# Tokens on the partitions for scores and probabilities, and the order of VectorE's evictions and maxima

### What does this kernel compute?

```python
# B=8, NQ=64, NKV=1601, 16 heads of 32; x is (8, 64, 512), context (8, 1601, 384)
q = layernorm(x) @ Wq.T + bq
k = context @ Wk.T + bk
v = context @ Wv.T + bv
attn = einsum('bihd,bjhd->bhij', q, k) * SCALE        # heads split off first
attn = softmax(attn, axis=-1)
out = einsum('bhij,bjhd->bihd', attn, v)
x = x + out.reshape(B, NQ, 512) @ Wo.T + bo
x = x + linear_attention(layernorm(x))                # elu+1 features
x = x + mixture_of_experts(x)                         # 8 experts, top 2
```

### What does the change do?

Scores are made with tokens on the partitions: 13 tiles of 124 tokens, each with 64 queries of one head as the moving side, over 96 contraction rows in which the three products of high and low parts are stacked. Keys are evicted into a staging buffer and stacked by DMA, queries likewise. The maximum of a query is now taken in stages: VectorE over the 13 tiles, a TensorE transpose, VectorE over the 124 rows, a TensorE matmul that spreads the row of maxima over the partitions, and ScalarE's copy of it. VectorE subtracts it from the scores, and ScalarE takes the exponential in SBUF. The probabilities need no transpose. Their high and low parts lie side by side as one stationary operand, so the output's low part comes on partitions 64 to 127, which ScalarE copies down. In VectorE's list, a step's last value eviction stands ahead of the next step's `tile_maxima`. ScalarE makes the context's high part in place of VectorE, and the loops over batch items are unrolled.

```diff
+            v0, v1 = (("v", hf) + v for v in VJOBS[2 * r:2 * r + 2])
+            return [v0, ("k", 2 * hf + r // 2, 2 * (r % 2)), ("k", 2 * hf + r // 2, 2 * (r % 2) + 1), v1]
...
-        LAG = 2
+        TURN, ROW, EXP = ("turn", 0), ("row", 0), ("exp", 0)
+
+        def plan_of(g, final):
+
+
+            jobs, pv = jobs_of(g, final), ("pv", g)
+            if final and g == NP - 1:
+                return jobs + [pv]
+            if len(jobs) == 2:
+                return jobs[:1] + [TURN] + jobs[1:] + [ROW, pv, EXP]
+            if len(jobs) == 3:
+                return jobs[:1] + [TURN] + jobs[1:2] + [ROW] + jobs[2:] + [EXP, pv]
+            at = {4: 1, 7: 3}[len(jobs)]
+            return jobs[:at] + [TURN] + jobs[at:at + 1] + [ROW] + jobs[at + 1:at + 2] + [EXP, pv] + jobs[at + 2:]
 
         def order_of(g, final):
 
-
-            jobs = jobs_of(g, final)
-            before = [("pv", g - 1)] if g else []
-            return jobs[:LAG] + before + jobs[LAG:] + ([("pv", g)] if g == NP - 1 else [])
+            return [job for job in plan_of(g, final) if job not in (TURN, ROW, EXP)]
...
+        def stack_keys(sp, i, g, made):
+
+            q, half = chunk_of(i, g), g % 2
+            sp.wait_ge(ring_free, made)
+            if q >= 2:
+                sp.wait_ge(s_full, 2 * q - 2)
+            for a in range(4):
+                for part, hl in enumerate((0, 1, 0)):
+                    sp.dma_start(k3[32 * part:32 * part + 32, 4 * (q % 2) + a, 2 * CH * half:2 * CH * (half + 1)],
+                                 kst[32 * a:32 * a + 32, hl, half, :]).then_inc(k3_in[half][a // 2], 16)
...
-        def pair_low(pool, n, first=False):
+        def pair_of(n):
+
+            return probs2[0:TK, n % 2].rearrange("p (x q) -> p x q", q=64)
+
+        def pair_low(pool, n):
 
             pool.wait_ge(p_hi_ok, n)
-            if not first:
-                pool.wait_ge(pt_lo_in, n * 16 - 16)
-            else:
-                pool.wait_ge(pads_ok, 2)
-            nc.gpsimd.tensor_tensor(p_lo[:, 0:TP], probs[:], p_hi[:, 0:TP], ALU.subtract).then_inc(p_lo_ok, 1)
+            nc.gpsimd.tensor_tensor(p_lo, pair_of(n), p_hi, ALU.subtract).then_inc(p_lo_ok, 1)
...
-        def pair_scores(g, par, n):
-
-            for i, q in enumerate((qcur_hi, qcur_lo)):
-                mm = nc.tensor.matmul(scores[:, n, 0:CH], q[:, par, g, :], kx[:, g, n * CH:(n + 1) * CH],
-                                      start=i == 0, stop=i == 1)
-            return mm
+        def pair_scores(pe, b, g):
+
+            q = 4 * b + g // 2
+            for half in range(2):
+                pe.wait_ge(k3_in[half][g % 2], 96 * (q + 1))
+            if g == 0:
+                pe.wait_ge(q_in, 192 * (b + 1))
+            for t in range(NT):
+                for s in range(2):
+                    mm = nc.tensor.matmul(st[:, t * P + 64 * s:t * P + 64 * s + 64],
+                                          k3[0:96, 4 * (q % 2) + 2 * (g % 2) + s, t * TK:(t + 1) * TK],
+                                          q3[0:96, b % 2, 2 * g + s, :], start=True, stop=True)
+            mm.then_inc(s_full, 1)
+
+        def turn_maxima(pe, n):
+
+            pe.wait_ge(tile_mx_ok, n)
+            nc.tensor.transpose(turned, tile_mx[0:TK, :], ident[0:TK, 0:TK]).then_inc(turned_ok, 1)
+
+        def maxima_row(pe, n):
+
+            pe.wait_ge(mx_ok, n)
+            nc.tensor.matmul(row_mx, mx[:, 0:1].to_broadcast([P, TK]), ident, start=True, stop=True).then_inc(row_full, 1)
 
         def pair_values(g, bank):
 
             for t in range(NT):
-                w = P if t < NT - 1 else LAST
-                for a in (0, 1) if t == 0 else (1, 0):
-                    pt, f = (pt_hi[:, g % 2], slice(0, 4 * HD + 1)) if a == 0 else (pt_lo[:, g % 2], slice(2 * HD, 4 * HD + 1))
-                    mm = nc.tensor.matmul(bank[:, f], pt[0:w, t, :], vx[0:w, t, g, f],
-                                          start=t == 0 and a == 0, stop=t == NT - 1 and a == 0)
+                w = TK if t < NT - 1 else LAST
+                for s in range(2):
+                    mm = nc.tensor.matmul(head_of(bank, s), pp[0:w, 2 * t + s].rearrange("p a q -> p (a q)"),
+                                          vx[0:w, t, g, VH * s:VH * s + 2 * HD + 1], start=t == 0 and s == 0, stop=t == NT - 1 and s == 1)
...
-                    nxt_par, nxt_g = (par, g + 1) if g < NP - 1 else (1 - par, 0)
-                    more = not (final and g == NP - 1)
-                    pe.wait_ge(exp_ok, i * NP + (g + 1))
-                    if g == NP - 1 and more:
-                        pe.wait_ge(q_ok, i + 2)
-                    if more:
-                        for m in range(NCH):
-                            mm = pair_scores(nxt_g, nxt_par, m)
-                        mm.then_inc(s_full, 1)
+                    pe.wait_ge(diff_ok, i * NP + (g + 1))
+                    if g < NP - 1:
+                        pair_scores(pe, i, g + 1)
+                    elif not final:
+                        pair_scores(pe, i + 1, 0)
                     if g == 4 and not final:
                         pe.wait_ge(ctx_lo_ok, i * KC + 2 * KC - 1)
-                    for job in order_of(g, final):
+                    for job in plan_of(g, final):
+                        if job == TURN:
+                            turn_maxima(pe, i * NP + (g + 2))
+                        elif job == ROW:
+                            maxima_row(pe, i * NP + (g + 2))
+                        if job in (TURN, ROW, EXP):
+                            continue
                         pe.wait_ge(ring_free, n0 + (n - RING + 1))
                         if job[0] == "pv":
-                            pe.wait_ge(pt_hi_in, i * (16 * NP) + 16 * (job[1] + 1))
-                            pe.wait_ge(pt_lo_in, i * (16 * NP) + 16 * (job[1] + 1))
+                            pe.wait_ge(p_hi_ok, i * NP + (g + 1))
+                            pe.wait_ge(p_lo_ok, i * NP + (g + 1))
                             mm = pair_values(job[1], ring[:, n % RING, :])
...
+                return nc.scalar.activation(kst[:, 0, n // 2, n % 2 * CH:(n % 2 + 1) * CH], ring[:, bank, 0:CH],
+                                            ACT.Identity, bias=bqk[:, 1, c:c + 1])
...
+        def low_rows(act, done, bank):
+
+            act.wait_ge(ring_free, done)
+            nc.scalar.copy(low_half, heads_of(bank)[64:128, :, HD:2 * HD + 1]).then_inc(low_half_ok, 1)
+
+        def keys_staged(act, i, g):
+
+            q = chunk_of(i, g)
+            if q:
+                for pair in range(2):
+                    act.wait_ge(k3_in[g % 2][pair], 96 * q)
...
+        def row_kept(act, n):
+
+            act.wait_ge(row_full, n)
+            if n > 1:
+                act.wait_ge(diff_ok, n - 1)
+            nc.scalar.copy(mx_row[0:TK, :], row_mx).then_inc(mx_row_ok, 1)
+
+        def ctx_high(act, k, par, landed):
+            act.wait_ge(raw_in[k], landed)
+            nc.scalar.copy(ctx_hi[:, par, k, :], raw[:, k, :]).then_inc(ctx_hi_ok, 1)
+
+        def pair_high(act, n):
 
             act.wait_ge(exp_ok, n)
-            if first:
-                act.wait_ge(pads_ok, 2)
-            else:
-                act.wait_ge(pt_hi_in, n * 16 - 16)
-            nc.scalar.copy(p_hi[:, 0:TP], probs[:]).then_inc(p_hi_ok, 1)
-
-        def exponentials(act, par, n, first=False):
-            if not first:
-                act.wait_ge(p_lo_ok, n - 1)
-            act.wait_ge(s_max, n)
-            nc.scalar.activation(probs[:].rearrange("p (a b) -> p a b", a=NCH), scores[:, :, 0:CH], ACT.Exp,
-                                 bias=nmx[:, par:par + 1], scale=SCALE / (WS * WS)).then_inc(exp_ok, 1)
+            nc.scalar.copy(p_hi, pair_of(n)).then_inc(p_hi_ok, 1)
+
+        def exponentials(act, n):
+            act.wait_ge(diff_ok, n)
+            nc.scalar.activation(pair_of(n), pair_of(n), ACT.Exp, scale=SCALE / (WS * WS)).then_inc(exp_ok, 1)
...
+                    plan = [job for job in plan_of(g, final) if job != TURN]
+                    for at_job, job in enumerate(plan):
+                        if ROW in plan[at_job + 1:at_job + 2]:
+                            row_kept(act, i * NP + (g + 2))
+                        if job == ROW:
+                            continue
+                        if job == EXP:
+                            exponentials(act, i * NP + (g + 2))
                         if job[0] == "pv":
+                            act.wait_ge(ring_full, n0 + (n + 1))
+                            low_rows(act, n0 + last, ring[:, n % RING, :])
                             n += 1
+                            last = n
+                        if job == EXP or job[0] == "pv":
+                            if either:
+                                pair_high(act, i * NP + (g + 2))
+                            either = True
                             continue
                         m += 1
                         if job[0] in WITH_HI:
```

(153 more changed lines are left out.)

155 lines of the change are left out of this document (66 added, 89 removed).

### What does the profiler show before the change?

How to read it: one execution, slowest core, us unless ns; L and a number is a source line. 1 busy time by engine, 2 the same in 40 slices (tenths; PEclk the granted TensorE clock), 3 DMA queues, 4 the chain that set the end, 5 groups by cost and what they waited for, 6 DMA issues and landing times.

```text
span 793.9 us, 16320 instructions
## 1 busy us (share of the span) xinstructions
PE 755.6 (95%) x6188; PEld 519.6 (65%) x6188; DVE 621.3 (78%) x1175; ACT 463.8 (58%) x578; POOL 313.7 (40%) x120
## 2 busy tenths in 40 slices
PE   4999999999899999979999999999998879999998
PEld 2567777777577777757777777777775546644443
DVE  7669988988598889858978987899888776774443
ACT  5557776767476677657677767778784532120110
POOL 2316534734363464426534743656334522200000
PEclk9999999999999999999999999999999979998999
DMA  8414686577647765864686487587884521101211
GB/s 313 129 30 93 94 212 110 100 146 165 81 92 171 155 103 109 196 83 88 134 194 101 88 181 157 116 195 146 175 155 92 134 68 54 54 1 57 102 53 53
DMA packets 225533, 94.90 MB, mean 120 GB/s; under 512 B 218664, under 2 KB 218792, under 8 KB 223664
## 3 DMA queue, kind: packets, MB, share of 16 engines
q1 hardware_dynamic: 225456, 93.83, 55.7%
HBM read 38.24 MB, written 1.05 MB: 49 GB/s over the span
## 4 chain that ended last, share of the span: by engine, by line
PE 76%; DVE 14%; issue 4%; ACT 4%; DMA 1%; SPq 0%; POOL 0%; DVEq 0%; ACTq 0%; POOLq 0%
PE banks L287 56%; PE banks L1014 9%; PE banks L1024 7%; DVE mx L1234 3%; DVE kv_mem L1222 2%; DVE kv_mem L1227 1%; PE banks L1039 1%; DVE qcur_hi L1261 1%; ACT kv_mem L1119 1%; DVE kv_mem L273 1%; DMA kv_mem<-in_wq 1%; PE banks L486 1%; PE banks L469 1%; ACT probs L1142 1%; PE banks L408 1%
## 5 line engine op out<-in xcount | busy, mean ns | idle before, releaser
L953 POOL TENSOR_TENSOR p_lo<-probs,p_hi 128x1604 f16<-128x1604 f32 x64 | 206.6, 3228 | 316.0 <-ACT p_hi L1136 264.4
L1119 ACT ACTIVATE kv_mem<-banks,bqk 64x401 f16<-64x401 f32 x256 | 150.5, 588 | 127.2 <-PE banks L287 125.5
L1222 DVE SCALAR_TENSOR_TENSOR kv_mem<-banks,bqk,kv_mem 64x401 f16<-64x401 f32 x256 | 162.8, 636 | 49.1 <-ACT kv_mem L1119 44.6
L287 PE MATMUL banks<-wkv_hi,ctx_hi 128*128 128x256 f16 (+1 forms) x624 | 170.1, 273 | 0.0
L287 PE MATMUL banks<-wkv_hi,ctx_lo 128*128 128x256 f16 (+1 forms) x624 | 170.0, 272 | 0.0
L287 PE MATMUL banks<-wkv_lo,ctx_hi 128*128 128x256 f16 (+1 forms) x624 | 170.0, 272 | 0.0
L287 PE MATMUL banks<-ctx_hi,wkv_hi 128*128 128x401 f16 x384 | 128.7, 335 | 1.8 <-DVE kv_mem L1222 1.7
L287 PE MATMUL banks<-ctx_hi,wkv_lo 128*128 128x401 f16 x384 | 128.1, 334 | 0.0
L287 PE MATMUL banks<-ctx_lo,wkv_hi 128*128 128x401 f16 x384 | 128.1, 334 | 0.0
L1142 ACT ACTIVATE probs<-banks,nmx 128x1604 f32<-128x1604 f32 x64 | 102.2, 1597 | 43.4 <-DVE nmx L1236 39.7
L1234 DVE TENSOR_REDUCE mx<-banks 128x1 f32<-128x1604 f32 x64 | 116.5, 1820 | 11.6 <-PE banks L1014 11.4
(11 more groups left out here) (157 smaller groups left out, 1029.5 us busy)
## 6 DMA issues: line engine op xcount, KB each, us to landing
ctx_raw<-in_ctxt SPq DMA_DIRECT2D x24, 802.0 KB, 5.4
ctx_raw<-in_we SPq DMA_DIRECT2D x8, 1024.0 KB, 4.9
xs<-in_x SPq DMA_DIRECT2D x4, 256.0 KB, 4.4
kv_mem<-in_wq SPq DMA_DIRECT2D x1, 1024.0 KB, 7.3
pt_hi<-p_hi SPq DMA_TRANSPOSE x64, 4.0
pt_lo<-p_lo SPq DMA_TRANSPOSE x64, 3.9
ctx_raw<-in_wop SPq DMA_DIRECT2D x1, 1024.0 KB, 5.1
ctx_raw<-in_wk SPq DMA_DIRECT2D x1, 1024.0 KB, 7.7
```

Of the source, the lines that this page charges most:

```text
L287: mm = nc.tensor.matmul(dst, (lh, ll)[a], (rh, rl)[b], start=first and i == 0, stop=last and i == n - 1)
L953: nc.gpsimd.tensor_tensor(p_lo[:, 0:TP], probs[:], p_hi[:, 0:TP], ALU.subtract).then_inc(p_lo_ok, 1)
L1119: a = nc.scalar.activation(kx[r, 2 * c + i, n * CH:(n + 1) * CH], ring[r, bank, 0:CH], ACT.Identity, bias=bqk[r, 1, c:c + 1])
L1222: d = nc.vector.scalar_tensor_tensor(kx[o, 2 * c + i, t], ring[r, bank, 0:CH], bqk[r, 1, c:c + 1], kx[r, 2 * c + i, t], ALU.add, ALU.subtract)
```

### How long did it take before?

| what | value |
|---|---|
| time, median of 2 runs | 793.15 us (791.37 to 794.94) |
| the profiled execution's own time | 795.71 us |
| its span | 793.9 us |
| busy: TensorE, VectorE, ScalarE, GpSimd | 755.6, 621.3, 463.8, 313.7 us |
| chain that ended last: TensorE, VectorE, issue, ScalarE | 76%, 14%, 4%, 4% |
| TensorE busy in 450 to 520 us, granted clock | 69.99 of 70 us, 1.00 |
| TensorE busy in 310 to 380 us, granted clock | 65.82 of 70 us, 0.98 |
| DMA queue 1: packets, share of 16 engines | 225456, 55.7% |

### What happened to the run time?

The kernel now needs 14.0% more time.

The kernel takes 904.75 us (904.12 to 905.38, 2 runs) against 793.15 us before. The ratio is 1.140, with a 95% interval from 1.133 to 1.147. The profiled execution's span is 902.3 us at a mean granted clock of 0.972; before it was 793.9 us at 0.983.

A forecast was written before the change was run, and what follows sets the result against it. A serial ring across engines was to bind at about 10.8 us per step against 9.06 before; 63 intervals add 110 us to 793, giving 903 us, 8 times in 10 between 868 and 940 us.

The forecast's parts named there:

- Less TensorE work per step: In the repeated steps, fewer columns were to save a few tenths of a microsecond of TensorE per step.
- The sum of the ring: From one pair's maximum to the next across engines, links were to sum to about 10.8 us per step.
- The turn and the second maximum: TensorE turning the maxima and VectorE reducing them, both in the serial ring, were estimated at 0.5 us.
- The row and its copy: The matmul spreading the row of maxima and its copy, in the serial ring, were estimated at 0.7 us.
- The fp16 copy and the maximum over the tiles: Links of the serial ring, put at 1.6 us on ScalarE and 1.89 us on VectorE.
- the start and the tail: The parts outside the 63 intervals between maxima were to hardly change.
- GpSimd beside the ring: GpSimd's 3.2 us subtraction was to stay outside the ring, its result being needed only in the following step.
- The loop returns: Unrolling was to save the returns of the loop, some 10 us in all.
- The other side: Last value eviction not held behind fp16 copy: ring loses some 3 us, TensorE binds at 8.5 us, about 758 us.

### Why was the prediction right, and which steps of it missed?

**The main cause.** The change closes a serial ring across four engines, and each step takes once around it: 10.36 us, or 10.84 us where the last value job of a step has two tiles of 124 tokens. A step before, with the same value and key matmuls, had been 8.53 us of unbroken TensorE work. The ring is subtraction 1.90, exponential 1.59, copy of the low output rows 0.21, fp16 copy of the probabilities 1.48, the last value eviction on ScalarE 0.38 and on VectorE 0.42, maximum over the tiles 1.81, transpose 0.33, nine key matmuls 1.54, row matmul 0.23 and its copy 0.28 us, and some 0.2 us of hand-overs. TensorE stands still for 1.64 us of each such step. The mean step grew from 9.06 to 10.66 us, which over 63 steps is 100.5 us of the 108.4 us by which the profiled span grew.

**That it is a ring was shown.** Doubling the score matmuls (1.45 us more TensorE work per step) left three steps in four at 10.36 us. Moving one instruction at a time shortened the step by about what the sum of the remaining links gives: the maximum ahead of the last value eviction on VectorE gave 9.30 us (9.1 summed) and 874.5 us in all; the value eviction ahead of the fp16 copy on ScalarE gave 9.64 us (9.5) and 874.1 us; the key matmuls ahead of the transpose gave 9.54 us (9.1) and 891.8 us.

**Less TensorE work per step: a miss, in sign.** The prediction said that TensorE would save a few tenths of a microsecond per step by fewer columns. Its work grew from 8.53 to 8.72 us. The product with the values did fall, from 1.14 to 0.82 us. The scores, at half the columns, rose from 1.36 to 1.45 us, and the transpose and the row brought 0.38 us. The number of moving columns doesn't price these matmuls; their spacing does, and the weight loads suggest why. Loads in the kernel after (busy us, mean ns):

```profile
L1053 PEld LDWEIGHTS banks<-q,kv_mem 96*124 96x124 f16 x884 | 54.4, 137 | 1.5 <-issue 1.5
...
L1073 PEld LDWEIGHTS banks<-kv_mem,pp 124*128 124x128 f16 x815 | 29.8, 97 | 5.0
```

A load of 124 columns takes 137 ns and one of 128 columns 97 ns. The number of rows is not the reason: with all 128 rows a load of 124 columns takes 135 ns, and with 113 rows one of 128 columns takes 98 ns. The 26 score matmuls with the first kind stand 1.45 / 26 = 56 ns apart, the 26 of the product with the second kind 0.82 / 26 = 32 ns, at 64 and 65 moving columns. The Trainium skill, in "TensorE: Matmul & The Clock Gate", section "Weight-path perf modes", says that the fast weight load is on when the number of weights is 128 and the type is not fp32. The trace's load times agree: 97 ns with 128 fp16 columns, 135 to 137 ns with 124, and 138 ns with 128 fp32 columns (the load for the transpose). That the slower load is what spreads the score matmuls is likely but not shown, as a padded tile of 128 columns was not tried.

**The sum of the ring: right in mechanism, 0.4 us too long per regular step.** 10.8 us stood against 10.36. The turn and the second maximum were put at 0.5 us; only the transpose's 0.33 us is in the ring, as the maximum's 0.29 us runs beside the key matmuls. The row and its copy were put at 0.7 us and took 0.51. The fp16 copy and the maximum over the tiles count 0.12 and 0.08 us less than put. TensorE was to be idle for around 2 us, and was for 1.64.

**The number owes something to luck.** The two-tile steps at 10.84 us and a few steps of 12 us and over, neither of which the sum had, brought the mean back to 671.3 / 63 = 10.66 us. That is still 63 x (10.8 - 10.66) = 9 us below the sum, and the start and the tail, which were to hardly change, grew by 4.2 and 3.7 us. So 903 us against the measured 904.75 us is in part terms that cancelled.

**GpSimd beside the ring: right.** Its subtraction takes 3.34 us and does not appear in the chain of a step.

**The loop returns: right.** Some 10 us were to be saved by unrolling the loops. Before, the two steps with a return of the loop took 14.96 and 14.79 us, where the same step of the other batch items took 9.4 to 9.5 us; that is 11 us. After, steps at these places take 10.36 us as all others. The gain is inside the means of 9.06 and 10.66 us.

**The other side was priced wrong.** If the last value eviction were not held behind the copy, the prediction had TensorE bind at 8.5 us per step and 758 us in all. The two changes of order that did this, one on VectorE and one on ScalarE, both took 874 us. Two things had been left out. A second ring lies just inside the first, through VectorE's 1.05 us of work on the pair's output, at 9.3 to 9.6 us. And SyncE's queue has 12 key copies per step at 0.63 us each, 7.6 us, and once per batch item 12 query copies between them, 8.6 us in the place looked at. There TensorE stood still for 1.78 us for its keys, and its granted clock then fell from 1.00 to 0.50 for a time. With the maximum moved, leaving out every third key copy (part of the scores' correction term) brought 874.5 down to 839.2 us. In the kernel as it was changed the queue is mostly hidden, as the ring gives it 10.36 us per step.

**What stays open.** The best time of the new layout was 839.2 us, 1.060 (1.055 to 1.064) of before, with the maximum moved and every third key copy left out, which also changes what is computed. All three changes of order together, with the same copies left out, took 858.8 us, since they closed another ring. Whether the layout can be faster than 793 us in some order was not shown. TensorE's own work, 8.97 us in the mean of one- and two-tile steps against a mean step of 9.06 us before with the loop returns in it, speaks against much of a gain.

### What carries over to other kernels?

Write down each engine's list for one step and follow one value around until it comes back to the same instruction of the next step. The step is at least the longer of that loop and of the fullest engine's work (here 10.17 us of links and 0.19 us of hand-overs against 8.72 us), and an instruction whose result the loop doesn't need (here the fp16 copy) lengthens the loop if it stands in a list ahead of one that the loop does need. The Trainium skill, in "TensorE: Matmul & The Clock Gate", section "Architectural detail", says that ScalarE and VectorE take their queues strictly in order; this trace agrees for ScalarE, as the last value eviction starts there 0.02 us after the copy's end although its matmuls had ended over 2 us before. After each cut sum the loops again: the next one was only about 1 us shorter here, and three cuts that helped one by one made a new loop together. Sum the DMA queue of the issuing engine like an engine's list, too: 12 copies of 0.63 us were hidden in a step of 10.36 us and showed in one of 9.30 us.

### What did the runs show that was not expected?

A stationary operand of 124 columns instead of 128 costs 137 in place of 97 ns to load, and the matmuls with 64 moving columns on it stand 56 ns apart, where those with 65 on 128 columns stand 32 ns apart. Under 256 moving columns the difference is hidden: the value projections stand 0.11 us apart with 128 and with 124.

A copy between partitions of 32 rows (50 KB) holds SyncE's queue for 0.59 us (the median of 768), while it lands 2.0 us after its issue; 12 of them are 7.6 us of a queue, and the page's share of 31.8% for that DMA queue shows nothing of it.

Late keys cost more than the wait itself. In the kernel with the maximum moved, TensorE stood still for 1.78 us up to 355.21 us; its granted clock was then 0.50 between 357 and 359 us, and 1.00 again from 360 us on. Not every stop is followed by this: the stops of 1.64 us in every step of the kernel after left the clock at 1.00 from 100 to 590 us.
